# The transfers that read x in blocks are issued from ScalarE's queue

### What does this kernel compute?

```python
def _L0_conv_ref(X, pattern, Wq, bq, Wk, bk):
    pat_k = pattern @ Wk.T + bk
    qry = jnp.einsum('bnld,ed->bnle', X, Wq) + bq
    weight = jnp.einsum('kd,bnld->bnlk', pat_k, qry) / temperature   # sqrt(128)
    weight = jax.nn.softmax(weight, axis=3)
    return jnp.einsum('bnlk,kd->bnld', weight, pattern)
...
x = x + _L0_conv_ref(_gn(x), L0_conv_pattern, L0_conv_Wq, L0_conv_bq, L0_conv_Wk, L0_conv_bk)
```

### What was edited?

The function that issues the block transfers moves from SP's program to ScalarE's; there it is called right behind the store of chunk w, for the blocks of chunk w + 9. GpSimd gets a wait for the load of a chunk in the ring x_sb ahead of its addition, for those chunks that are read in blocks.

```diff
@@ block.sync
-            def read_blocks(w):
-
-                n = block_number[w]
-                wait_group(sp, logits_ready, raw_reader(n) * GROUP_CHUNK + GROUP_CHUNK - 1)
...
-                for j in range(BLOCKS):
-                    sp.dma_start(
-                        raw_of(n)[j * BLOCK:(j + 1) * BLOCK, :].rearrange("p (t i c) -> p t i c", i=BLOCKS, c=BLOCK),
-                        blocks[j]).then_inc(blocks_read[raw_place(n)[0]], 16)
-
...
                 load_ahead(b, a)
-                if w + READ_LEAD in block_number:
-                    read_blocks(w + READ_LEAD)
@@ block.gpsimd
+                w = g // GROUP_CHUNK
+                if w in block_number and w % CHUNKS >= HELD and g % GROUP_CHUNK == 0:
+
+                    r = b * AGAIN + w % CHUNKS - HELD
+                    pool.wait_ge(x_loaded[r % XBUFS], (r // XBUFS + 1) * 16)
                 wait_group(pool, scaled, g)
@@ block.scalar
+            def read_blocks(w):
+
+                n = block_number[w]
+                wait_group(act, logits_ready, raw_reader(n) * GROUP_CHUNK + GROUP_CHUNK - 1)
+                b, a = divmod(w, CHUNKS)
+                blocks = x_chunks[b * CHUNKS + input_chunk(a)].rearrange(
+                    "(i p) (t j c) -> j p t i c", i=BLOCKS, j=BLOCKS, c=BLOCK)
+                for j in range(BLOCKS):
+                    act.dma_start(
+                        raw_of(n)[j * BLOCK:(j + 1) * BLOCK, :].rearrange("p (t i c) -> p t i c", i=BLOCKS, c=BLOCK),
+                        blocks[j]).then_inc(blocks_read[raw_place(n)[0]], 16)
+
...
                 if s >= STORE_LAG and (s - STORE_LAG) % GROUP_CHUNK == GROUP_CHUNK - 1:
-                    store((s - STORE_LAG) // GROUP_CHUNK)
+                    w = (s - STORE_LAG) // GROUP_CHUNK
+                    store(w)
+                    if w + READ_LEAD in block_number:
+                        read_blocks(w + READ_LEAD)
```

More of the change, by code:

```diff
@@ L288, in load_first @@
                 load_again(i)
-            def read_blocks(w):
-                n = block_number[w]
-                wait_group(sp, logits_ready, raw_reader(n) * GROUP_CHUNK + GROUP_CHUNK - 1)
-                b, a = divmod(w, CHUNKS)
-                blocks = x_chunks[b * CHUNKS + input_chunk(a)].rearrange(
-                    "(i p) (t j c) -> j p t i c", i=BLOCKS, j=BLOCKS, c=BLOCK)
-                for j in range(BLOCKS):
-                    sp.dma_start(
-                        raw_of(n)[j * BLOCK:(j + 1) * BLOCK, :].rearrange("p (t i c) -> p t i c", i=BLOCKS, c=BLOCK),
-                        blocks[j]).then_inc(blocks_read[raw_place(n)[0]], 16)
             for i in range(RING_READ_LEAD):
```

### What does the profiler show before the change?

One profiled execution on the slowest core, in us unless ns is written; L12 is line 12 of the kernel. 1 busy time (PEld: TensorE's weight loads), 2 busy tenths in 40 slices (PEclk: granted clock), 3 DMA queues, 4 the chain that ended last, 5 costly groups with the idle time before them and its releaser, 6 DMA issues.

```text
span 2449.3 us, 71044 instructions
## 1 busy us (share of the span) xinstructions
PE 2348.3 (96%) x20853; PEld 2326.5 (95%) x20853; DVE 2286.1 (93%) x11231; ACT 1947.5 (80%) x5728; POOL 1230.1 (50%) x1241
## 2 busy tenths in 40 slices
PE   0699999999999999999999999999999999999998
PEld 0599999999999999999999999999999999999998
DVE  6899999999999999999999999999999999988897
ACT  0487878888888888888888888888788878888887
POOL 0154545555555555555455555555455545555555
PEclk9899999999999999999999999999999999999999
DMA  9789999899979999899997999989999899787995
GB/s 391 291 296 302 333 294 293 252 328 329 328 256 296 320 313 323 250 294 328 323 325 239 315 327 325 300 251 311 321 314 292 264 312 322 230 225 200 272 274 183
DMA packets 587528, 719.10 MB, mean 294 GB/s; under 512 B 443408, under 2 KB 443792, under 8 KB 587152
## 3 DMA queue, kind: packets, MB, share of 16 engines
q1 hardware_dynamic: 528832, 478.42, 66.0%
q10 hardware_dynamic: 58320, 236.15, 24.6%
HBM read 478.54 MB, written 235.93 MB: 292 GB/s over the span
## 4 chain that ended last, share of the span: by engine, by line
PE 90%; DMA 3%; SPq 2%; DVE 2%; issue 1%; ACT 0%; POOL 0%; POOLq 0%; DVEq 0%; ACTq 0%
PE mix_ps L633 32%; PE logit_ps L618 31%; PE turn_ps L626 15%; PE xT_ps L598 11%; SPq L298 2%; DVE stats L423 2%; DMA slab<-in_x_dram 2%; DMA raw_sb<-in_x_dram 1%; SPq L238 0%; DMA out_dram<-x_sb 0%; ACT y_sb L375 0%; DVE shift_sb L476 0%; PE logit_ps L577 0%; ACT prob_sb L382 0%; DVE logit_ps L469 0%
## 5 line engine op out<-in xcount | busy, mean ns | idle before, releaser
L353 POOL TENSOR_TENSOR x_sb<-x_sb,y_sb 128x384 f32<-128x384 f32 x960 | 964.8, 1005 | 877.6 <-ACT y_sb L375 877.6
L375 ACT ACTIVATE y_sb<-mix_ps,rsum 128x128 f32<-128x128 f32 x3600 | 1062.0, 366 | 283.8 <-DVE rsum L485 241.6
L469 DVE CUSTOM_DVE_ANT_0 logit_ps<-logit_ps,bias_sb 128x128 f32<-128x128 f32 x3600 | 939.6, 315 | 82.5 <-PE logit_ps L618 63.7
L633 PE MATMUL mix_ps<-pat_aug,prob_sb 128*128 128x129 f32 x7200 | 1008.0, 276 | 7.4 <-ACT prob_sb L382 3.0
L633 PEld LDWEIGHTS mix_ps<-pat_aug,prob_sb 128*128 128x128 f32 x7200 | 899.2, 192 | 18.4 <-issue 12.4
L618 PE MATMUL logit_ps<-M_sb,xT_sb 128*128 128x128 f32 x5382 | 749.7, 275 | 11.0 <-DVE shift_sb L476 11.0
L618 PEld LDWEIGHTS logit_ps<-M_sb,xT_sb 128*128 128x128 f32 x5382 | 672.8, 192 | 12.2 <-DVE shift_sb L476 12.2
L476 DVE TENSOR_TENSOR shift_sb<-logit_ps,top 128x384 f32<-128x384 f32 x1200 | 643.5, 536 | 18.2 <-DVE top L469 0.9
L423 DVE BATCH_NORM_STATS2 stats<-slab 128x6 f32<-128x360 f32 x1280 | 651.5, 519 | 4.2 <-DMA slab<-in_x_dram 4.2
L382 ACT ACTIVATE prob_sb<-turn_ps 128x384 f32<-128x384 f32 x1200 | 600.6, 500 | 18.2 <-PE turn_ps L626 18.2
L626 PE MATMUL turn_ps<-ident,shift_sb 128*128 128x128 f32 x3600 | 590.4, 273 | 0.0
(11 more groups left out here) (53 smaller groups left out, 360.6 us busy)
## 6 DMA issues: line engine op xcount, KB each, us to landing
slab<-in_x_dram SPq DMA_DIRECT2D x400, 576.0 KB, 7.5
x_sb<-in_x_dram SPq DMA_DIRECT2D x320, 576.0 KB, 6.0
out_dram<-x_sb ACTq DMA_DIRECT2D x320, 576.0 KB, 5.8
out_dram<-slab ACTq DMA_DIRECT2D x80, 576.0 KB, 4.4
raw_sb<-in_x_dram SPq DMA_DIRECT2D x268, 144.0 KB, 6.3
slab<-in_x_dram SPq DMA_DIRECT2D x96, 144.0 KB, 6.0
Wk_sb<-in_L_conv_Wk_dram ACTq DMA_DIRECT2D x1, 64.0 KB, 4.3
pat_aug<-in_L_conv_pattern_dram ACTq DMA_DIRECT2D x1, 64.0 KB, 5.4
```

The lines of the kernel that those rows point to most:

```text
L353: pool.tensor_tensor(group_columns(g), group_columns(g), y_sb[:, g % RING, :], ALU.add).then_inc(added, 1)
L375: last = act.activation(tile(y_sb, g % RING, t), tile(mix_ps, g % BANKS, t, C, W1), ACT.Copy, scale=rsum[:, g % RING, t:t + 1])
L469: last = dve.tensor_tensor_reduce(own, own, bias_sb[:, :], 1.0, LOWEST, ALU.add, ALU.max, top[:, g % RING, t:t + 1])
L633: last = pe.matmul(tile(mix_ps, g % BANKS, t, W1, W1), tile(prob_sb, g % RING, t), pat_aug[:, :], start=True, stop=True)
```

### How long did it take before?

| | before |
|---|---|
| time, median of 3 runs (lowest to highest) | 2452.63 us (2448.41 to 2455.84) |
| profiled execution: time / span | 2451.48 us / 2449.3 us |
| granted TensorE clock, mean | 0.995 of full |
| TensorE matmul busy | 2348.3 us (96%) |
| VectorE busy | 2286.1 us (93%) |
| ScalarE busy | 1947.5 us (80%) |
| GpSimd busy | 1230.1 us (50%) |
| DMA queue q1 (SP): packets, MB, share of 16 engines | 528832, 478.42, 66.0% |
| DMA queue q10 (ScalarE): packets, MB, share of 16 engines | 58320, 236.15, 24.6% |

### What was predicted before the run?

TensorE, busy 96% of the span and fed by ScalarE, was taken to set the time. 2453 us plus 264 us of stops (91 chunks of 2.9 us) less 25 us of late blocks gave about 2690 us, range 2520 to 2830 us.

### Faster or slower?

The edit cost 26.7% of the run time.

The changed kernel takes 3106.56 us (median of 4 runs, 3104.02 to 3111.02), the kernel before 2452.80 us (median of 4, 2448.41 to 2455.84): a ratio of 1.267, 95% interval 1.264 to 1.270. It is 654 us slower. The range of 2520 to 2830 us did not hold it.

A forecast was written before the change was run, and what follows sets the result against it.

The forecast's parts named there:

- the chance of 0.84 for slower: Whole kernel: slower by over 0.3% was given 0.84, within 0.3% 0.05, faster by over 0.3% 0.11.
- The way to the other side: On ScalarE: shortest issues overlap running activations, slack absorbs them; kernel about 2428 us; faster by over 0.3% had 0.11.
- four issues hold ScalarE for 4.0 us: ScalarE's stream, each of 91 chunks: four block issues, at the last image's median of 1.0 us, keep activations back 4.0 us.
- one large transfer in front: ScalarE's queue after the change: only one large transfer precedes an issue, as in the last image, hence 1.0 us each.
- about 1.1 us of slack: Where ScalarE issues a chunk's blocks: 0.76 us of waiting plus 0.3 us behind the exponential, leaving a 2.9 us TensorE stop.
- the late blocks: VectorE's waits for blocks that landed late, 25 us in total, were to be removed by the change.
- the sum: Whole kernel: 2453 us, plus 264 us of TensorE stops, less 25 us of late blocks, about 2690 us.

The follow-up runs named there:

- after: The changed kernel, with ScalarE in place of SP issuing the block transfers, against the kernel without the change: 3106.56 us, ratio 1.267.
- before: The kernel without the change, in which SP issues the block transfers: 2452.80 us.

### Why the time grew, and where the prediction went wrong

The main cause is that ScalarE's instruction stream is held while it issues the block transfers. The 364 issues last 595.3 us; in all 91 chunks the next activation behind the four issues in the program begins at least 0.10 us after the end of the fourth; and TensorE, which needs an exponential of ScalarE's for each mix product, waited for it 509.3 us where it had waited 3.0 us. When the issues were left on SP and ScalarE was held by scratch work for as long, in the same places, the kernel took 3169.45 us in one run, against 3106.56 us with the change and 2450.34 us without it: the hold is enough, and no transfer has to move for it. When ScalarE issued the same transfers one in each of four groups in place of four in a row, the kernel took 2613.49 us.

The second part of the loss is TensorE's clock. Outside the stops of over 2 us the granted clock was 0.50, the 1.2 GHz level, for 345 us in all, and the same matmuls were busy 165 us longer (2513.0 against 2348.3 us). When extra matmuls filled part of each stop, the time at the low level fell to 195 us and the kernel's own matmuls were 72 us shorter. The Trainium skill, in "TensorE: Matmul & The Clock Gate", section "HAM oscillation — how this bites in real kernels", describes a kernel in which idle stretches of TensorE throw it back to the lower clock again and again, so that each stretch of work starts slow. The trace agrees: 77 of the 94 stops over 2 us between two matmuls had the low level in them or within 1 us behind them.

Point by point:

- That the change would be slower, because issues in ScalarE's stream keep its activations back and TensorE cannot win the time back: right in the mechanism, and the chance of 0.84 for slower leant the right way. The way to the other side, that the issues run while activations already handed over still execute, does not show: only one activation began within any of the 364 issues, 0.03 us behind the start of one.
- That four issues hold ScalarE for 4.0 us: this is the step that failed. It took the median issue of the last image, 1.0 us, four times. The four issues of a chunk are not alike: in after their medians by position, in the first 67 chunks, are 0.63, 1.53, 2.94 and 0.92 us, and a stop is made by their sum. Measured, the hold is 595.3 / 91 = 6.5 us for a chunk. The trace of before had the figure: its 364 issues on SP last 685.3 us together, 7.5 us for a chunk, and the largest single one was 11.45 us. Even in its last image, from which the 1.0 us was taken, four issues add up to 6.2 us on average. The thought that one large transfer in front would be all that ScalarE's issues meet, so that the last image could stand for all, did not hold either: in after, in the first 67 chunks, four issues took 7.4 us on average from the first start to the last end, in the last image 4.5 us.
- That TensorE has about 1.1 us of slack at such a place: right. The hold less TensorE's wait for the exponential is 0.94 us for a chunk, in after and also when the transfers read whole rows; when ScalarE was held by scratch work, it is 1.2 us.
- That the late blocks would no longer cost VectorE 25 us: right, that wait has gone from the trace. Whether the kernel gained the 25 us by it no run shows, and it is small beside the rest.
- That nothing but the stops is lost: this term was missing from the sum. TensorE's clock was low in and behind the stops, which cost some 165 us more.

With the measured hold and the slack of the prediction, 91 x (6.5 - 1.1) = 491 us, and 493 us is by how much TensorE's idle time grew; the slower matmuls add 165 us.

On the issues: the Trainium skill, in "Perfetto Trace Analysis", section "DMA Instruction — HWDGE (DVE, Sync)", lets the profiled time of such an instruction end when the issuing sequencer is free for the next one. The trace agrees for ScalarE: four issues ended at 1041.71 us, and the next scaling began at 1041.82 us. The Trainium skill, in "DMA: Bandwidth & Descriptors", section "Issuing engines are not separate DMA queues", calls the time to initiate a DMA "usually small relative to the DMA itself". Here the median issue of a block transfer is 1.1 us beside 6.6 us to its landing, and yet four of them in a row cost TensorE 5.6 us, as the engine that issues has other work waiting.

What stays open is why an issue is long. With whole rows in place of runs of 128 bytes the 364 issues shrank from 595.3 to 236.7 us, but the load on the DMA engines shrank as well. The packets in the traces say something of the third issue. In each of the 91 chunks of after it ended only when at least 613 of the chunk's packets of 128 bytes had started (the two transfers ahead of it have 2304), while in 75 of them the second issue ended before any had. The same holds with the issues on SP (at least 564) and with a group's work between two issues (at least 733), taken over the chunks that begin with no older block packet left to start. The first packet of a chunk starts 2.1 to 5.6 us behind the start of its first issue in after. So the third issue lasts at least until the DMA engines have begun with the transfers ahead of it, also when it stands apart from them; that it waits for room which those packets give up is a reading that no run tested.

### What carries over to other kernels?

A transfer is not free for the engine that issues it: read the length of its issue in the trace, sum it over all that stand in a row (the median misleads when the lengths differ), and set the sum against the slack of the engine that waits for the issuing one. An engine with no work of its own is the place for transfers of many short runs, even where its issues are long: with 685 us of issues on SP, TensorE was idle for 101 us of the whole span, the start among it. Where the waiting engine is TensorE, a stop of some us can also cost clock behind it, here one third on top of the stops themselves.

### What did the runs show of the hardware that was not expected?

- Issues of like transfers differ in length by their place in the row: 0.63, 1.53, 2.94 and 0.92 us in the median of the first 67 chunks in after, and 0.58, 1.73, 3.46 and 0.94 us on SP before. With about 1 us between the end of one and the start of the next they were still 0.63, 1.33, 2.54 and 0.59 us.
- Even a transfer of 32 rows of 4608 bytes held the issuing engine for 0.50 us in the median, where a store of 128 such rows took 0.34 us.
- With equal holds of 6.6 us, made by scratch activations on ScalarE, the clock was low more often (93 low stretches, mean clock 0.906) than with the uneven issues of about the same sum (81, 0.913), and the matmuls took 75 us more.
